# Two-layer graph attention with FFN and two layer norms on eight cores: softmax row sums from ScalarE's accumulator output

## Chip, cores and metric

The kernel runs on all 8 cores of one Trainium2 chip. Each core takes 16 of the 128 graphs and no core talks to another. The metric is the device time in microseconds of the slowest core.

## What is computed

`x` is [128, 64, 256]: 128 graphs of 64 nodes with 256 features. `adj` is one 64x64 adjacency matrix for all of them. All is fp32.

```python
def _gat_heads(x, adj, W, a):            # W: [H,F,O], a: [H,2O]
    Wh = einsum('bnf,hfo->bhno', x, W)
    f1 = einsum('bhno,ho->bhn', Wh, a[:, :O]); f2 = einsum('bhno,ho->bhn', Wh, a[:, O:])
    e = f1[:, :, :, None] + f2[:, :, None, :]
    e = where(e > 0, e, 0.01 * e)
    e = where(adj[None, None] > 0, e, -1e9)
    attn = softmax(e, axis=-1)           # rows of 64
    return einsum('bhnm,bhmo->bhno', attn, Wh)

h = elu(_gat_heads(x, adj, W_heads, a_heads))       # 4 heads of 256: h is [B, N, 1024]
out = elu(_gat_heads(h, adj, W_out[None], a_out[None])[:, 0])
y = relu(out @ w1 + b1) @ w2 + b2 + out
result = layernorm(x + layernorm(y) * gamma + beta)
```

## The kernel before

A core's 16 graphs are 1,024 rows: 8 tiles of 128 rows (two graphs each), in 4 chunks of two tiles. The products that need fp32 precision are split: an operand is held as a rounded high part (a ScalarE copy, `copy` at L405) and a low part (a subtraction on VectorE or GpSimd, written POOL here), and TensorE multiplies high by high, high by low and low by high.

**Layer 1** works by units, `UNITS = ((0, 1), (1, 1), (2, 2), (4, 2), (6, 2))`: first tile and number of tiles, 4 heads each. Units 0 and 1 are chunk 0; they are the units in `ACT_SHIFTS`. For unit u: TensorE adds up the scores in PSUM (`score_spread`), the leaky relu and the row maxima follow (`maxima_1`, negated, L798), then `exp_1`. For the units 0 and 1 this is 4 ScalarE activations of 128x64, one for each head, with the negated maximum as bias (L436); for the others VectorE or GpSimd subtracts the maxima first and one activation takes 128x512 (L440). Then VectorE has `sums_1` (L809), `inverse_z1` (L815) and `scale_1` (L821), and TensorE transposes the result (`att_transpose`, L1234). In chunk 0 the features are projected first (`first_product`), copied by ScalarE (`xw_copy`), and multiplied by the attention (`first_attend`, L1264); the transposed attention of tile 0 is copied by ScalarE (`pt_copy`, tile `att0T`), that of tile 1 by VectorE (L828). Later chunks attend first (`attend`) and project behind it (`head_high`, `head_low`). Elu takes ScalarE (`h_exps` L480, `h_ramp` L485) and VectorE (`h_finish` L847); then `h_high` (ScalarE) and `h_low` (GpSimd) split h, and `project_high` and `project_low` (L1316, L1317, L1322) multiply it by W_out.

**Layer 2** works by runs of tiles, `RUNS = ((0, 2), (2, 2), (4, 2), (6, 1), (7, 1))`. For run j: the row products with a_out on VectorE (`score_sum_2`, an operation with an accumulator output, L762), `spread_g2` (L852), the scores on TensorE (`score_spread_2`, L1341), `scores_2` on ScalarE (L507), `maxima_2` on VectorE (L859), and `exp_2` (L520). The block-diagonal tile `att2` is zero outside its two 64x64 blocks, so `exp_2` has two activations of 64x64 for each tile: one on partitions 0 to 63, one on 64 to 127. Behind it come, on TensorE, `att2_transpose` (L1349), on ScalarE the copy `pt2_copy` (tile `att2T`), on TensorE `attend_2` (L1358). On VectorE come `sums_2` (L866), over the whole 128 columns of each `att2` tile, and `inverse_z2` (L872); its result is the scale of the elu (`o_exps` L533, `o_finish` L885). Then follow the FFN (`ffn_in` L1383, `relu` L569 and L574, `ffn_out` L1405) and the two layer norms, mostly on VectorE.

Every engine has its order written out by hand as a list of such calls; engines wait for each other with semaphores only. On VectorE `sums_1(0)`, `sums_1(1)` and each `sums_2(j)` stand in this list, not always next to the reciprocal that they feed. The semaphore `nm1` counts sum and reciprocal of every unit (`N_STEPS = 2` each); `sm2[j]` counts maximum and sum of run j. TensorE's list interleaves layer 1 of later chunks with layer 2 of earlier ones, from the first projection until about 91 us.

Of the kernel before, what the change touches and what calls it, by code (L numbers as in the profile page):

```python
# [9 lines left out]
ACT = mybir.ActivationFunctionType  # L10
X = mybir.AxisListType.X
# [4 lines left out]
BIG = float(2.0 ** 100)  # L16
ALPHA = 0.01
EPS = 1e-5
N_STEPS = 2
UNITS = ((0, 1), (1, 1), (2, 2), (4, 2), (6, 2))  # L20
UNIT_BANKS = (6, 4, 5, 6, 6)

# [8 lines left out]
ACT_SHIFTS = (0, 1)  # L31


def build(nc, x_nodes, x_cols, x_rows, W_first, W, W_last_t, W_out, w12, a_rows, rows3, out_rows, out):
# [11 lines left out]
    with ExitStack() as ctx:  # L46
        def sb(name, shape, dt=F32):
            return ctx.enter_context(nc.sbuf_tensor(name, [P] + shape, dt))[:]

        def sem(name):  # L50
            return ctx.enter_context(nc.semaphore(name))
# [33 lines left out]
        e1_all = e1_flat.rearrange("p (j m) -> p j m", m=N)  # L85
# [10 lines left out]
        nmx1, z1 = (sb(n, [TILES * HD]) for n in ("nmx1", "z1"))  # L96
# [12 lines left out]
        diag2, e2_all = sb("diag2", [TILES, N]), sb("e2_all", [TILES, N])  # L109
        nmx2, z2, rz2 = (sb(n, [TILES]) for n in ("nmx2", "z2", "rz2"))  # L110
        att2, att2T = sb("att2", [TILES, P]), sb("att2T", [TILES, P])
# [25 lines left out]
        f_done, f_out, s_done, leaky, sm1, exp1 = (sem(n) for n in ("f_done", "f_out", "s_done", "leaky", "sm1", "exp1"))  # L137
# [7 lines left out]
        diag2_ready, s2_done, leaky2, exp2, z2_ready, pt2_done, pt2_out = (sem(n) for n in ("diag2_ready", "s2_done", "leaky2", "exp2", "z2_ready", "pt2_done", "pt2_out"))  # L145
        sm2, ln1, ln2 = ([sem(f"{n}_{j}") for j in range(len(RUNS))] for n in ("sm2", "ln1", "ln2"))
# [3 lines left out]
        inv1_done, inv2_done, nm1 = (sem(n) for n in ("inv1_done", "inv2_done", "nm1"))  # L150

        def unit_tiles(u):
            return slice(UNITS[u][0], sum(UNITS[u]))
# [8 lines left out]
        def heads_of(x, u):  # L162

            t = unit_tiles(u)
            return x[:, t.start * HD:t.stop * HD]
# [14 lines left out]
        def shifts_of(u):  # L180

            return shifted[u in POOL_SHIFTS], sum((v in POOL_SHIFTS) == (u in POOL_SHIFTS) and v not in ACT_SHIFTS for v in range(u + 1))
# [5 lines left out]
        def steps_1(u, n):  # L188

            return sum(1 if v in F1_ON_PE else 3 for v in range(u)) + n - 2 * (u in F1_ON_PE)  # L190

        def pt_read(u):

            return (pt_first[u], 4) if u < T else (pt_lo, 2 * (u - T + 1))

        def run_tiles(j):
            return slice(RUNS[j][0], sum(RUNS[j]))
# [203 lines left out]
        def _(act):  # L401
            s_ = nc.scalar
# [26 lines left out]

            def exp_1(u):  # L430

                e, nmx = heads_of(e1_all, u), heads_of(nmx1, u)
                if u in ACT_SHIFTS:
                    act.wait_ge(sm1, steps_1(u, 3))
                    for j in range(UNITS[u][1] * HD):
                        last = s_.activation(e[:, j], e[:, j], ACT.Exp, bias=nmx[:, j:j + 1])  # L436
                    last.then_inc(exp1, 1)
                else:
                    act.wait_ge(*shifts_of(u))
                    s_.activation(e, e, ACT.Exp).then_inc(exp1, 1)  # L440
# [69 lines left out]
            def exp_2(j):  # L510

                act.wait_ge(sm2[j], 1)
                if j == 0:
                    act.wait_ge(s_zero, 2)
                r = run_tiles(j)
                for t in range(r.start, r.stop):
                    for b in range(2):

                        n = slice(b * N, (b + 1) * N)
                        last = s_.activation(att2[n, t, n], e2_all[n, t], ACT.Exp, bias=nmx2[n, t:t + 1])  # L520
                last.then_inc(exp2, 1)

            def pt2_copy(j):
# [63 lines left out]
            wo_high(0)  # L587
            scores_low(1)
            exp_1(0)
            exp_1(1)  # L590
            x_high(1)
            pt_copy()
# [119 lines left out]
        def _(dve):  # L712
            v_ = nc.vector
# [65 lines left out]
            def scores_1(u):  # L779

                k, e = UNITS[u][1] * HD, heads_of(e1_all, u)
                psum = ps[:, UNIT_BANKS[u], 0:k * N].rearrange("p (j m) -> p j m", m=N)
                dve.wait_ge(s_done, u + 1)
                v_.tensor_add(e, psum, f_of(u, 0).unsqueeze(2).broadcast_to([P, k, N])).then_inc(sm1, 1)
# [7 lines left out]
            def maxima_1(u):  # L792

                if u in F1_ON_PE:
                    dve.wait_ge(leaky, u + 1)
                else:
                    dve.wait_ge(sm1, steps_1(u, 2))
                v_.tensor_reduce(heads_of(nmx1, u), heads_of(e1_all, u), axis=X, op=ALU.max, negate=True).then_inc(sm1, 1)  # L798

            def less_max_1(u):  # L800

                k, e, nmx = UNITS[u][1] * HD, heads_of(e1_all, u), heads_of(nmx1, u)
                dve.wait_ge(sm1, steps_1(u, 3))
                v_.tensor_add(e, e, nmx.unsqueeze(2).broadcast_to([P, k, N])).then_inc(shifted[0], 1)

            def sums_1(u):

                dve.wait_ge(exp1, u + 1)
                v_.reduce_sum(heads_of(z1, u), heads_of(e1_all, u), axis=X).then_inc(nm1, 1)  # L809

            def inverse_z1(u):

                z = heads_of(z1, u)
                dve.wait_ge(nm1, N_STEPS * u + 1)
                v_.reciprocal(z, z).then_inc(nm1, 1)  # L815

            def scale_1(u):

                k, e, z = UNITS[u][1] * HD, heads_of(e1_all, u), heads_of(z1, u)
                dve.wait_ge(nm1, N_STEPS * (u + 1))  # L820
                v_.tensor_mul(e, e, z.unsqueeze(2).broadcast_to([P, k, N])).then_inc(scaled, 1)  # L821

            def pt_copy():
# [15 lines left out]
            def y_low(c, ft):  # L839

                dve.wait_ge(y_hi_s, y_count(c, ft))
                v_.tensor_sub(y_place(Y_lo, ft), y_psum(ft), y_place(Y_hi, ft).bitcast(F32)).then_inc(y_lo_s, T)  # L842

            def h_finish(c, h):

                dve.wait_ge(h_min, HD * c + h + 1)
                v_.scalar_tensor_tensor(h_full[:, h], h_full[:, h], -1.0, ps[:, h], ALU.mult, ALU.max).then_inc(h_elu, 1)  # L847

            def spread_g2(j):
                r, k = run_tiles(j), RUNS[j][1]  # L850
                dve.wait_ge(g2_out, r.stop)
                v_.tensor_mul(diag2[:, r], ident64.unsqueeze(1).broadcast_to([P, k, N]),  # L852
                              g_all[:, r, 1:2].broadcast_to([P, k, N])).then_inc(diag2_ready, 1)
# [4 lines left out]
                dve.wait_ge(leaky2, j + 1)  # L858
                v_.tensor_reduce(nmx2[:, r], e2_all[:, r], axis=X, op=ALU.max, negate=True).then_inc(sm2[j], 1)  # L859

            def sums_2(j):

                r = run_tiles(j)

                dve.wait_ge(exp2, j + 1)
                v_.reduce_sum(z2[:, r], att2[:, r], axis=X).then_inc(sm2[j], 1)  # L866

            def inverse_z2(j):

                r = run_tiles(j)  # L870
                dve.wait_ge(sm2[j], 2)
                v_.reciprocal(rz2[:, r], z2[:, r]).then_inc(z2_ready, 1)  # L872

            def o_minimum(j):
# [57 lines left out]
            def stats_1(j):  # L932
                if SUM_ON_PE[j]:
                    dve.wait_ge(ff_done, j + 1)

                    v_.memset(spare[:, 3 * j + 2:3 * j + 3], 0.0).then_inc(ln1[j], 1)
                else:

                    dve.wait_ge(ln1[j], 1)
                partial_statistics(j, ln1[j], ffn_sum(j), st1)  # L940
# [15 lines left out]
            def residual_1(j):  # L956
                r = run_tiles(j)

                dve.wait_ge(ln1[j], 5 - (j in ROOT_1))
                if j in ROOT_1:  # L960
                    dve.wait_ge(inv1_v, ROOT_1.index(j) + 1)
                else:
                    dve.wait_ge(inv1_done, j + 1)
                dve.wait_ge(xb_done, 1)
                for t in range(r.start, r.stop):
                    last = v_.scalar_tensor_tensor(xr[:, t], z_all[:, t], rs1[:, t:t + 1], xr[:, t], ALU.mult, ALU.add)  # L966
                last.then_inc(ln1[j], 1)
# [9 lines left out]
            def eps_2(j):  # L977
                add_eps(j, ln2[j], 0, mv2, ve2)
# [34 lines left out]
            maxima_1(0)  # L1013
            maxima_1(1)
            scores_1(2)
            sums_1(0)
            inverse_z1(0)
            leaky_1(2)
            scale_1(0)
            maxima_1(2)  # L1020
            sums_1(1)
            inverse_z1(1)
            scale_1(1)
            less_max_1(2)
# [33 lines left out]
            maxima_2(0)  # L1058
            y_low(2, 0)
            less_max_1(4)  # L1060
            sums_2(0)
            y_low(2, 1)
            inverse_z2(0)
            o_minimum(0)
# [16 lines left out]
            stats_1(0)  # L1081
            join_1(0)
            h_finish(2, 3)
            sums_2(1)
            y_low(3, 0)
            inverse_z2(1)
            y_low(3, 1)
# [18 lines left out]
            shift_2(0)  # L1106
            h_finish(3, 3)
            stats_1(1)
            sums_2(2)
            inverse_z2(2)  # L1110
            join_1(1)
            o_minimum(2)
# [6 lines left out]
            maxima_2(3)  # L1119
            score_sum_2(3, 1, 1)  # L1120
            residual_1(1)
            sums_2(3)
            spread_g2(4)
            score_sum_2(3, 1, 0)
            inverse_z2(3)
# [2 lines left out]
            join_2(1)  # L1128
            o_minimum(3)
            o_finish(3)  # L1130
            sums_2(4)
            eps_2(1)
            add_out(2)
            inverse_z2(4)
# [531 lines left out]
```

## Time and profile before

| | us |
|---|---|
| times of two runs | 108.95 and 120.98 (median 114.97) |
| the profiled execution's own time | 109.27 |
| its span on the slowest core | 107.5 (cores 106.1 to 107.5) |
| busy: TensorE | 98.3 (91%) |
| busy: VectorE | 82.5 (77%) |
| busy: ScalarE | 79.4 (74%) |
| busy: GpSimd | 57.7 (54%) |

In the run of 120.98 us some cores had a lower clock, which happens to this program now and then and has nothing to do with its text; the profiled execution is an undisturbed one. Rows are those of core 4, the slowest. Times count from the first instruction. PE is TensorE's matmul side, PEld its weight loads, DVE is VectorE, ACT is ScalarE, POOL is GpSimd. In a timeline row the first number is the start, the second the time until the end of the last of its instructions; in brackets stands how long the engine had been idle before it and what ended that. The duration of one instruction includes its latency, so instructions of one engine overlap, and their step (start to start) is shorter than a duration.

### The profile page before, as it was taken

To read this page: it belongs to the slowest core of one execution; us is meant where nothing else is said; L and a number is where in the kernel's file an instruction comes from. 1 tells how busy PE (TensorE), PEld (TensorE's weight loads), DVE (VectorE), ACT (ScalarE), POOL (GpSimd) and SP (SyncE) were. 2 spreads that over 40 slices of the span, in tenths; PEclk is the share of its full clock that TensorE was granted. 3 is DMA by queue.
4 is the path that set the end of the run, shared out by engine and by line. 5 is a ranking of instruction groups with operands and counts; after the bars stand their busy time and mean duration, and the time that the engine had idled before them with its cause. 6 is when DMAs were issued, how large, how long until landed. Compare 5 with 4: busy or idle time off the path is not lost. (4 is left out here: it accounts for less than half of the span.)

```text
span 107.5 us, 2085 instructions; the slowest of 8 cores (106.1 to 107.5 us)
## 1 busy us (share of the span) xinstructions
PE 98.3 (91%) x702; PEld 90.7 (84%) x702; DVE 82.5 (77%) x247; ACT 79.4 (74%) x168; POOL 57.7 (54%) x51
## 2 busy tenths in 40 slices
PE   4997999999999999999999999999999999899600
PEld 4997987999699999799999999999999998669200
DVE  3593467985988869799684599793996799987991
ACT  4240829799998989898459999868798766848860
POOL 4123708259789899569304469952087870056000
PEclk9999999999999999999999999999999999999997
DMA  3979999995000000000000000000000002000025
GB/s 62 192 213 343 308 345 318 335 362 218 12 0 0 9 0 0 0 6 0 0 0 0 0 6 0 0 0 0 0 9 3 0 0 101 0 0 6 0 113 180
DMA packets 3195, 8.44 MB, mean 79 GB/s; under 512 B 360, under 2 KB 624, under 8 KB 2928
## 3 DMA queue, kind: packets, MB, share of 16 engines
q1 hardware_dynamic: 3168, 8.29, 24.2%
q8 instruction: 6, 0.10, 0.4%
q14 instruction: 5, 0.04, 0.1%
q10 hardware_dynamic: 16, 0.01, 0.1%
HBM read 7.25 MB, written 1.05 MB: 77 GB/s over the span
## 5 line engine op out<-in xcount | busy, mean ns | idle before, releaser
L327 POOL TENSOR_TENSOR h_lo<-h_full,h_hi 128x512 fp32r<-128x512 f32 x16 | 21.0, 1321 | 18.9 <-ACT h_hi L405 17.6
L1316 PE MATMUL ps<-Wo_hi,h_hi 128*128 128x256 f32 x64 | 17.0, 293 | 0.2 <-ACT h_hi L405 0.2
L1317 PE MATMUL ps<-Wo_lo,h_hi 128*128 128x256 f32 x64 | 16.3, 282 | 0.0
L1289 PE MATMUL ps<-Y_hi,W_hi 128*128 128x256 f32 x48 | 12.7, 293 | 0.0
L1316 PEld LDWEIGHTS ps<-Wo_hi,h_hi 128*128 128x128 f32 x64 | 12.1, 188 | 0.4 <-issue 0.4
L847 DVE SCALAR_TENSOR_TENSOR h_full<-h_full,ps 128x512 f32<-128x512 f32 x16 | 10.8, 684 | 2.0 <-ACT h_full L485 1.7
L1290 PE MATMUL ps<-Y_hi,W_lo 128*128 128x256 f32 x48 | 12.2, 282 | 0.0
L1317 PEld LDWEIGHTS ps<-Wo_lo,h_hi 128*128 128x128 f32 x64 | 12.1, 189 | 0.1
L1322 PE MATMUL ps<-Wo_hi,h_lo 128*128 128x256 f32 x64 | 11.9, 290 | 0.0
L480 ACT ACTIVATE h_full<-ps 128x512 f32<-128x512 f32 x16 | 9.4, 595 | 3.1 <-PE ps L1297 3.0
L485 ACT ACTIVATE h_full<-h_full,ones 128x512 f32<-128x512 f32 x16 | 11.4, 721 | 0.2
L405 ACT ACTIVATE h_hi<-h_full 128x512 fp32r<-128x512 f32 x16 | 9.9, 624 | 0.4 <-DVE h_full L847 0.4
L1322 PEld LDWEIGHTS ps<-Wo_hi,h_lo 128*128 128x128 f32 x64 | 9.4, 189 | 0.1
L1289 PEld LDWEIGHTS ps<-Y_hi,W_hi 128*128 128x128 f32 x48 | 9.1, 189 | 0.1
L1290 PEld LDWEIGHTS ps<-Y_hi,W_lo 128*128 128x128 f32 x48 | 9.1, 189 | 0.1
L300 POOL TENSOR_TENSOR Wo_lo<-place_Wo,Wo_hi 128x512 fp32r<-128x512 f32 x4 | 5.1, 1286 | 6.7 <-ACT Wo_hi L405 6.7
L295 POOL TENSOR_TENSOR W_lo<-place_W,W_hi 128x512 fp32r<-128x512 f32 x4 | 4.3, 1092 | 7.4 <-ACT W_hi L405 7.4
L842 DVE TENSOR_TENSOR Y_lo<-ps,Y_hi 128x1024 fp32r<-128x1024 f32 x6 | 7.3, 1222 | 1.2 <-ACT Y_hi L405 1.2
L1405 PE MATMUL ps<-w_sb,place_W 128*128 128x256 f32 x32 | 8.0, 388 | 0.1
L1383 PE MATMUL ps<-place_xT,w_sb 128*128 128x256 f32 (+1 forms) x40 | 7.9, 340 | 0.0
L1297 PE MATMUL ps<-Y_lo,W_hi 128*128 128x256 f32 x48 | 7.8, 285 | 0.0
L307 POOL TENSOR_TENSOR x_lo<-place_x,x_hi 128x1024 fp32r<-128x1024 f32 x3 | 7.6, 2531 | 0.0
(141 smaller groups left out, 285.5 us busy)
## 6 DMA issues: line engine op xcount, KB each, us to landing
place_x<-in_x_nodes SPq DMA_DIRECT2D x3, 512.0 KB, 13.2
place_xT<-in_x_cols SPq DMA_DIRECT2D x4, 256.0 KB, 9.7
place_Wo<-in_W_out SPq DMA_DIRECT2D x1, 1024.0 KB, 10.9
xr<-in_x_rows SPq DMA_DIRECT2D x1, 1024.0 KB, 17.8
place_W<-in_W SPq DMA_DIRECT2D x3, 256.0 KB, 7.4
out<-xr SPq DMA_DIRECT2D x3, 256.0 KB, 2.0
w_sb<-in_w SPq DMA_DIRECT2D x1, 512.0 KB, 14.3
rows_sb<-in_rows SPq DMA_DIRECT2D x1, 384.0 KB, 14.7
```

Source lines behind the costliest of these rows:

```text
L327: g_.tensor_sub(h_lo[:, h], h_full[:, h], h_hi[:, h].bitcast(F32)).then_inc(h_lo_s, 1)
L405: return s_.activation(dst, src, ACT.Copy)
L480: s_.activation(h_full[:, h], ps[:, h], ACT.Exp).then_inc(h_exp, 1)
L485: s_.activation(h_full[:, h], h_full[:, h], ACT.Relu, bias=ones[:, 0:1], scale=-1.0).then_inc(h_min, 1)
L847: v_.scalar_tensor_tensor(h_full[:, h], h_full[:, h], -1.0, ps[:, h], ALU.mult, ALU.max).then_inc(h_elu, 1)
L1289: mm(place, W_hi[:, h, ft, o], Y_hi[:, ft, h], start=ft == 0 and ot == 0, stop=False)
L1290: mm(place, W_lo[:, h, ft, o], Y_hi[:, ft, h], start=False, stop=False)
L1316: mm(place, h_hi[:, h, n], Wo_hi[:, h * OT + i], start=h == 0 and i == 0, stop=False)
L1317: mm(place, h_hi[:, h, n], Wo_lo[:, h * OT + i], start=False, stop=False)
L1322: ins = mm(ps[:, 4 + t, 0:WC], h_lo[:, h, n], Wo_hi[:, h * OT + i], start=False, stop=h == HD - 1 and i == OT - 1)
L1383: ins = mm(h1_place(j, ft), w1_sb[:, ot, ft * P:(ft + 1) * P], oT[:, r, ot], start=ot == 0, stop=ot == OT - 1)
L1405: ins = mm(ps[:, FFN_BANKS[j], i * O:(i + 1) * O], h1[:, t, ft], w2_sb[:, ft], start=ft == 0 and not SUM_ON_PE[j], stop=ft == FT - 1)
```

## The change

The activations of `exp_1(0)`, `exp_1(1)` and of every `exp_2` get an accumulator output (`accum_out`): the sum of what an instruction writes along its row, one number for each partition. `exp_1` writes it to its head's column of `z1`, `exp_2` to the tile's column of `z2`, on the partitions of its block. `sums_1` is no longer called for the units 0 and 1, and `sums_2` is gone; for the units 2 to 4 of layer 1 `sums_1` stays. `inverse_z1` of the units 0 and 1 waits for `exp1`, and `inverse_z2` for `exp2`. `z_steps` counts the new steps of `nm1`. No call changes its place in the lists.

```diff
@@ exp_1
-                e, nmx = heads_of(e1_all, u), heads_of(nmx1, u)
+                e, nmx, z = heads_of(e1_all, u), heads_of(nmx1, u), heads_of(z1, u)
...
-                        last = s_.activation(e[:, j], e[:, j], ACT.Exp, bias=nmx[:, j:j + 1])
+                        last = s_.activation(e[:, j], e[:, j], ACT.Exp, bias=nmx[:, j:j + 1], accum_out=z[:, j:j + 1])
@@ exp_2
-                        last = s_.activation(att2[n, t, n], e2_all[n, t], ACT.Exp, bias=nmx2[n, t:t + 1])
+                        last = s_.activation(att2[n, t, n], e2_all[n, t], ACT.Exp, bias=nmx2[n, t:t + 1],
+                                             accum_out=z2[n, t:t + 1])
@@ nm1 is counted by a new function
+        def z_steps(u, n):
+
+            return sum(1 if v in ACT_SHIFTS else 2 for v in range(u)) + n - (u in ACT_SHIFTS)
@@ inverse_z1 and scale_1
-                dve.wait_ge(nm1, N_STEPS * u + 1)
+                if u in ACT_SHIFTS:
+                    dve.wait_ge(exp1, u + 1)
+                else:
+                    dve.wait_ge(nm1, z_steps(u, 1))
...
-                dve.wait_ge(nm1, N_STEPS * (u + 1))
+                dve.wait_ge(nm1, z_steps(u, 2))
@@ sums_2 is gone, inverse_z2
-                v_.reduce_sum(z2[:, r], att2[:, r], axis=X).then_inc(sm2[j], 1)
...
-                dve.wait_ge(sm2[j], 2)
+                dve.wait_ge(exp2, j + 1)
                 v_.reciprocal(rz2[:, r], z2[:, r]).then_inc(z2_ready, 1)
@@ VectorE's list: these calls are left out, each at its place
-            sums_1(0)
...
-            sums_1(1)
...
-            sums_2(0)
...
-            sums_2(1)
...
-            sums_2(2)
...
-            sums_2(3)
...
-            sums_2(4)
```

## Rows read from the trace of the kernel before

**Rows 1.** Table by stages: stretch, its length, busy us of each engine, clock, DMA.
```profile
29.00:50.00 21.00, 21.00 (x171) 20.23 (x170) 18.26 (x32) 19.69 (x36) 17.93 (x13) 1.00 0.01 2
...
70.00:91.00 21.00, 21.00 (x157) 20.09 (x156) 17.15 (x54) 16.35 (x37) 10.91 (x10) 1.00 0.04 14
```

**Rows 2.** TensorE's waits from 28.5 to 91 us: us, times, longest.
```profile
PE ps L1316 <- ACT h_hi L405: 0.2, 1, 0.2
```

**Rows 3.** Timeline of ScalarE, start of the kernel (start, us, ...).
```profile
16.76 2.01 ACT L436 ACTIVATE e_all<-e_all,nmx 128x64 f32<-128x64 f32 x8
...
20.38 1.16 ACT L405 ACTIVATE att0T<-ps 64x128 f32<-64x128 f32 x4 [0.67 <-PE ps L1234]
```

**Rows 4.** Timeline of TensorE, the same stretch.
```profile
19.05 0.96 PE L1203 MATMUL ps<-score_w,place_xT 128*128 128x8 f32 x8
19.87 0.41 PE L1234 MATMUL ps<-ident,e_all 128*128 128x128 f32 x2
...
28.48 0.36 PE L1316 MATMUL ps<-Wo_hi,h_hi 128*128 128x256 f32 x1 [0.21 <-ACT h_hi L405]
```

**Rows 5.** Groups by line and form: count, busy us, mean ns.
```profile
L866 DVE TENSOR_REDUCE z<-att 128x2 f32<-128x256 f32 x3 | 1.2, 409 | 0.0
...
L809 DVE TENSOR_REDUCE z<-e_all 128x4 f32<-128x256 f32 x2 | 0.8, 412 | 0.0
```

**Rows 6.** Timeline of VectorE: `scale_1(0)`.
```profile
19.34 0.42 DVE L821 TENSOR_TENSOR e_all<-e_all,z 128x256 f32<-128x256 f32 x1
```

**Rows 7.** Bounds for a read: VectorE's accumulator pairs; ScalarE's smallest operations.
```profile
41.88 0.08 DVE L762 DVE_READ_ACCUMULATOR2_ANT g_all<- 128x1 f32 x1
41.88 0.42 DVE L762 CUSTOM_DVE_ANT_0 z_all<-ps,out_rows_sb 128x256 f32<-128x256 f32 x1
...
99.43 0.20 ACT L551 ACTIVATE root_spare<-eps_sb 128x1 f32<-128x1 f32 x1
99.54 0.61 ACT L574 ACTIVATE place_W<-ps,place_W 128x128 f32<-128x128 f32 x2
...
L557 ACT ACTIVATE ve<-mv,eps_sb 128x1 f32<-128x1 f32 x2 | 0.6, 284 | 0.0
```

**Rows 8.** Timelines around `exp_2` of the runs 0, 1 and 2.
```profile
47.86 1.42 ACT L520 ACTIVATE att<-e_all,nmx 64x64 f32<-64x64 f32 x4
...
49.47 0.38 PE L1349 MATMUL ps<-ident,att 128*128 128x128 f32 x2
...
65.42 1.42 ACT L520 ACTIVATE att<-e_all,nmx 64x64 f32<-64x64 f32 x4
...
67.17 0.38 PE L1349 MATMUL ps<-ident,att 128*128 128x128 f32 x2
...
81.06 1.42 ACT L520 ACTIVATE att<-e_all,nmx 64x64 f32<-64x64 f32 x4 [0.28 <-DVE nmx L859]
...
83.66 0.36 ACT L405 ACTIVATE att2T<-ps 128x256 f32<-128x256 f32 x1
...
84.08 1.13 PE L1358 MATMUL ps<-place_Wo,att2T 128*128 128x256 f32 x4
```

**Rows 9.** Timelines of the tail: runs 3 and 4.
```profile
90.15 0.70 ACT L520 ACTIVATE att<-e_all,nmx 64x64 f32<-64x64 f32 x2 [0.29 <-DVE nmx L859]
...
91.74 0.84 ACT L569 ACTIVATE place_W<-ps,place_W 128x256 f32<-128x256 f32 x2
...
93.07 0.70 ACT L520 ACTIVATE att<-e_all,nmx 64x64 f32<-64x64 f32 x2
...
91.13 0.27 PE L1349 MATMUL ps<-ident,att 128*128 128x128 f32 x1
91.64 0.20 PE L1341 MATMUL ps<-mask_b,ident_b 128*128 128x64 bf16 x1 [0.23 <-DVE diag L852]
...
94.46 0.27 PE L1349 MATMUL ps<-ident,att 128*128 128x128 f32 x1
...
93.91 0.28 DVE L866 TENSOR_REDUCE z<-att 128x1 f32<-128x128 f32 x1
```

More of the change, by code:

```diff
@@ L18 @@
 EPS = 1e-5
-N_STEPS = 2
 UNITS = ((0, 1), (1, 1), (2, 2), (4, 2), (6, 2))
@@ L859, in maxima_2, with inverse_z2 @@
                 v_.tensor_reduce(nmx2[:, r], e2_all[:, r], axis=X, op=ALU.max, negate=True).then_inc(sm2[j], 1)
-            def sums_2(j):
+            def inverse_z2(j):
                 r = run_tiles(j)
                 dve.wait_ge(exp2, j + 1)
-                v_.reduce_sum(z2[:, r], att2[:, r], axis=X).then_inc(sm2[j], 1)
-            def inverse_z2(j):
-                r = run_tiles(j)
-                dve.wait_ge(sm2[j], 2)
                 v_.reciprocal(rz2[:, r], z2[:, r]).then_inc(z2_ready, 1)
```

## The prediction

> **What bounds the kernel now.** I read the table by stages first [rows 1]. The reader is to see that TensorE is busy for the whole of the stretch from 29 to 50 us and of that from 70 to 91 us (21.00 of 21.00 each), while VectorE (18.26 and 17.15) and ScalarE (19.69 and 16.35) have gaps. A busy TensorE need not be a fed one, so I then read its list of waits for 28.5 to 91 us [rows 2]: 0.2 us in all, once. For over 60 us TensorE takes its next matmul as soon as it has issued the last. Two things follow. Time taken off VectorE in this stretch is worth nothing by itself. And whatever makes TensorE wait there, in its fixed order, is added to the end, since nothing later gives it back.
>
> Ahead of the stretch the timeline shows another bound [rows 3]. ScalarE waits 0.67 us for the transposes of unit 0, starts `pt_copy` at 20.38, and no later row of its timeline shows idle time before `h_high(0, 0)`, for which TensorE has waited when it takes its first projection at 28.48 [rows 3, 4]. So the start is set by TensorE's order up to the transposes at 19.87 [rows 4], and by ScalarE's queue after them. Behind 91 us the path alternates between transposes, copies, relus and matmuls [rows 9], and the last operations are VectorE's layer norms.
>
> **What the change removes.** Seven reductions on VectorE: `sums_1(0)` and `sums_1(1)`, 0.41 us each, and five `sums_2`, three of 0.41 over two tiles and two of 0.28 over one [rows 5, 9]: 2 x 0.41 + 3 x 0.41 + 2 x 0.28 = 2.6 us. What each would have to release:
> - `sums_1(0)`: the scale behind it ended at 19.76 [rows 6], and the transposes that want it come at 19.87, right behind eight score terms that TensorE has issued without a pause since 19.05 [rows 4]. TensorE's order sets them, not VectorE. Gain 0. `sums_1(1)` is the same: its transposes come behind `first_product(3)` in TensorE's list.
> - `sums_2(0)` to `sums_2(2)` lie in the stretch in which TensorE never waits. Gain 0.
> - `sums_2(3)` stands ahead of `spread_g2(4)`, for which TensorE waited 0.23 us at 91.64 [rows 9]. Without it that spread comes 0.2 us earlier. But the next long piece on the path, `ffn_out(2)`, wants the relu that ScalarE started at 91.74 behind its copy of the transposes of 91.13 and ended at 92.58 [rows 9]; it has nothing to do with the spread. Gain 0.
> - `sums_2(4)` ends at 94.19, and its reciprocal is wanted only by `o_exps(4)`, behind transposes that TensorE takes at 94.46, then a copy and `attend_2(4)` [rows 9]. Gain 0.
>
> The removed wait of `inverse_z2` on `sums_2` becomes one on `exp2`, which `sums_2` had waited for already.
>
> **What it adds.** The trace shows what an accumulator output costs on VectorE: a second instruction of 0.08 us behind the main one [rows 7]. I assume the same split on ScalarE: 8 accumulator reads in `exp_1(0)` and `exp_1(1)`, 16 in `exp_2`. The Trainium skill, "VectorE: DVE Perf Modes", section "Two Vector instructions with no wait between them", says so for VectorE ("two instructions, the main one and an accumulator read"); the pairs in the trace agree, and no run shown so far tells of ScalarE.
>
> Their price r, per read, is not in this trace and is bounded:
> - Below: on VectorE the next instruction starts at the same time as the read (both at 41.88) [rows 7]. So r can be as low as 0.
> - Above: the smallest ScalarE operation with a pointer operand, 128x1, is 0.284 us long [rows 7]. If the read took all of that with nothing over it, r is 0.28.
> - Nearest row: an operation of one element on ScalarE, started at 99.43, lets the next one start at 99.54, though it is 0.20 long [rows 7]. ScalarE overlaps neighbours; also eight exponentials of layer 1 take 2.01 us together, 0.25 each, less than a single 128x1 operation with a pointer [rows 3, 7]. A read is an operation of one element per partition on the same engine, so I take this step: r = 0.11.
>
> The page "ScalarE: Activation LUTs" of the Trainium skill, section "What ACT_TABLE_LOAD costs", has 186 ns for an ACTIVATE without pointer operands before its elements and 93 ns of overlap between neighbours. The measured 0.20 for one element, with 0.11 to the next start, agrees with it [rows 7]. An estimate from that page for a read is 93 ns, and the sum below would be 0.8 us instead of 1.1.
>
> **Where the added time lands.** On ScalarE everything queued behind the exponentials moves; for each place I ask how much room there was until TensorE wants the result. Between the end of a ScalarE operation and the TensorE instruction that takes it lie 0.05 us (copy ending at 84.02, matmul at 84.08) [rows 8].
> 1. Start. Eight reads delay `x_high(1)` and then `pt_copy`, which has 0.67 us of room. From there to `h_high(0, 0)` nothing on ScalarE is idle, so the rest reaches TensorE whole: 8r - 0.67 = 0.21. Queued behind are the copies of heads 2 and 3, `exp_1(2)`, the splits of W_out and x, `h_exps` and `h_high(0, 0)`.
> 2. Run 0. Exponentials end at 47.86 + 1.42 = 49.28, transposes at 49.47 [rows 8]: room 0.19 - 0.05 = 0.14. 4r - 0.14 = 0.30. `y_high(2, 1)` stands behind the exponentials on ScalarE, and VectorE's `y_low(2, 1)` waits for it; that call stood behind `sums_2(0)`, which is gone, and I take it as covered. Without that cover it would cost up to 0.14 more, the part of 4r that this sum leaves out.
> 3. Run 1. End 65.42 + 1.42 = 66.84, transposes 67.17: room 0.28 [rows 8]. 4r - 0.28 = 0.16.
> 4. Run 2. End 82.48; then `h_ramp`, `h_high(3, 2)` and `pt2_copy(2)` follow without a gap up to 84.02, and `attend_2(2)` takes the copy at 84.08, 0.05 behind its end, as one that had waited for it [rows 8]. No room: 4r = 0.44.
> 5. Run 3 (one tile, two reads): end 90.85, transposes 91.13 [rows 9], room 0.23, more than 2r = 0.22. 0.
> 6. Run 4: end 93.77, transposes 94.46 [rows 9], room 0.64. 0.
>
> Sum: 0.21 + 0.30 + 0.16 + 0.44 = 1.11 us, against the profiled execution's own 109.27 us (span 107.5): 110.4. The two times shown are 108.95 and 120.98, so their median of 114.97 is not what this sum stands on; 109.27 lies 0.3% above the lower one. Were the cover of 0.67 us at the start gone, that place would cost 0.88 instead of 0.21.
>
> **Rivals.**
> - A, the reads are free, as on VectorE (r = 0). Nothing is gained and nothing paid: 109.3 us. For it: rows 7. Against it: the shortest step of a ScalarE operation that I found in the trace is the 0.11 of that row.
> - B, the reads are whole operations with nothing over them. This is the slower side, at the same places; it decides from r = 0.16 on, where 0.61 + 0.50 + 0.36 + 0.64 + 0.09 = 2.2 us. At r = 0.20 it is 0.93 + 0.66 + 0.52 + 0.80 + 0.17 = 3.1 (112.4), at r = 0.28 it is 1.57 + 0.98 + 0.84 + 1.12 + 0.33 = 4.8 (114.1). For it: the exponentials of layer 2 alternate between the lower and the upper 64 partitions and take 1.42 us for four, 0.36 each, where those of layer 1, of the same 64 columns, take 0.25 [rows 3, 8]; something there makes each wait for the one before, and could make each wait for the read too. Against it: those of layer 1 overlap. The section of the VectorE page named above has a rule of that kind, that an instruction whose operands start in another quadrant of partitions is held until all earlier ones have finished; if ScalarE keeps it, the reads of layer 2 are the ones that are paid in full.
> - C, VectorE's relief counts. All 2.6 us off would be 106.7 us. It would have to come from places where ScalarE or TensorE wait for VectorE; between 28.5 and 91 us TensorE has none [rows 2], and ScalarE's waits before exponentials hang on maxima, 0.28 us at 81.06 [rows 8], ahead of which no reduction was removed.
>
> **How the numbers follow.** Forecast (r from 0.05 to 0.16) 0.47; A 0.20; B (r above 0.16) 0.27; C 0.04; 0.02 for the rest. The likeliest gives 110.4, by itself 109.4 to 111.4. The range goes down to 108.8 (A, with a span as short as in the lower time shown) and up to 112.8 (r = 0.22), which leaves out the costly half of B and C. What a measurement here can tell from no change is about 2%, or 2.2 us: slower than that is B with a little of the forecast's upper end, 0.28; faster is C, 0.04; within, 0.68.
>
> **What would show it.** Right: two instructions per exponential on ScalarE, 24 reads in all; the eight of layer 1 go from 2.01 to about 2.9 us; four of layer 2 from 1.42 to about 1.9; TensorE gets waits on `att2` or `att2T` at the runs 0, 1 and 2; the last stretch keeps its length. Wrong: no wait of TensorE in the middle although the reads cost 0.1 (then the room was more than the rows show), exponentials of layer 2 that take 2.5 us (B), or TensorE's stretch from 28.5 starting earlier than before (C).

## The result, and the profile after

| | before | changed |
|---|---|---|
| median of all its runs | 109.14 us (108.43 to 120.98, 10 runs) | 110.6 us (110.13 to 111.36, 11 runs) |
| ratio | 1 | 1.0167, 95% interval 1.0128 to 1.0206 |
| profiled execution, its own time | 109.27 us | 110.29 us |
| its span on the slowest core | 107.5 us | 108.0 us |
| busy VectorE / ScalarE | 82.5 / 79.4 us | 80.1 / 81.6 us |

The change makes the kernel slower, by 1.8 us in the ratio (1.67% of 109.1) and by 1.0 us from one profiled execution to the other. VectorE's busy time fell by 2.4 us and nothing came of it. Here and below, ratios and spans leave out the executions in which some cores ran at a visibly lower clock, as in that of 120.98 us, while medians of the device time are over all executions.

The slowest core of the changed kernel is core 0, that of the rows of before was core 4. The cores do not start alike, so I compare times counted from the first exponential of layer 1: it starts at 16.76 us in [rows 3] and at 16.22 here.

The groups by line and form (count | busy us, mean ns | idle before) show what was added:

```profile
L523 ACT ACTIVATION_READ_ACCUMULATOR att<-e_all,nmx 64x1 f32 x16 | 3.0, 187 | 0.0
L439 ACT ACTIVATE e_all<-e_all,nmx 128x64 f32<-128x64 f32 x8 | 2.7, 334 | 0.0
L439 ACT ACTIVATION_READ_ACCUMULATOR e_all<-e_all,nmx 128x1 f32 x8 | 1.5, 187 | 0.0
```

These are 8 + 16 = 24 reads of 0.187 us. Their price is not this duration but what they add to the step. The timeline of ScalarE at the start of the changed kernel, which answers to [rows 3]:

```profile
16.22 0.34 ACT L439 ACTIVATE e_all<-e_all,nmx 128x64 f32<-128x64 f32 x1
16.46 0.19 ACT L439 ACTIVATION_READ_ACCUMULATOR e_all<-e_all,nmx 128x1 f32 x1
16.55 0.34 ACT L439 ACTIVATE e_all<-e_all,nmx 128x64 f32<-128x64 f32 x1
...
18.78 0.19 ACT L439 ACTIVATION_READ_ACCUMULATOR e_all<-e_all,nmx 128x1 f32 x1
18.88 1.04 ACT L408 ACTIVATE x_hi<-place_x 128x1024 fp32r<-128x1024 f32 x1
19.82 0.84 ACT L408 ACTIVATE att0T<-ps 64x128 f32<-64x128 f32 x3
```

A read starts 0.24 us after its exponential, where the next exponential started before, and the next one follows 0.09 later: r = 0.093 in layer 1 (from 16.22 to 18.88 are 2.66 us for eight pairs, 0.33 each; the eight exponentials of before had a step of 0.24). The copy `pt_copy` starts 19.82 - 16.22 = 3.60 us after the first exponential, in [rows 3] 20.38 - 16.76 = 3.62: the start lost nothing.

Run 0 of layer 2, the answer to the first lines of [rows 8]:

```profile
47.39 0.35 ACT L523 ACTIVATE att<-e_all,nmx 64x64 f32<-64x64 f32 x1
47.62 0.20 ACT L523 ACTIVATION_READ_ACCUMULATOR att<-e_all,nmx 64x1 f32 x1
47.84 0.35 ACT L523 ACTIVATE att<-e_all,nmx 64x64 f32<-64x64 f32 x1
...
48.99 0.18 ACT L523 ACTIVATION_READ_ACCUMULATOR att<-e_all,nmx 64x1 f32 x1
...
48.88 0.28 PE L1310 MATMUL ps<-Wo_lo,h_hi 128*128 128x256 f32 x1
49.23 0.44 PE L1342 MATMUL ps<-ident,att 128*128 128x128 f32 x2
```

From the first exponential to the end of the last read it is 1.78 us, where the exponentials took 1.42. TensorE issued its last projection at 48.88, would have gone on at 49.00, and takes the transposes at 49.23, 0.06 after that read. That is the wait of 0.23 us that the prediction placed here. Run 2, timelines of TensorE and ScalarE:

```profile
82.49 0.28 PE L1310 MATMUL ps<-Wo_lo,h_hi 128*128 128x256 f32 x1
82.87 0.44 PE L1342 MATMUL ps<-ident,att 128*128 128x128 f32 x2
...
84.00 0.36 ACT L408 ACTIVATE att2T<-ps 128x256 f32<-128x256 f32 x1
...
84.41 1.13 PE L1351 MATMUL ps<-place_Wo,att2T 128*128 128x256 f32 x4
```

The last projection starts at 82.49 and the transposes at 82.87, so TensorE waits 0.26 us there; the copy ends at 84.36 and `attend_2(2)` starts 0.05 behind it, as before.

And the tail, TensorE's timeline around run 3, which answers to [rows 9]:

```profile
91.49 0.29 PE L1342 MATMUL ps<-ident,att 128*128 128x128 f32 x1
91.80 0.20 PE L1334 MATMUL ps<-mask_b,ident_b 128*128 128x64 bf16 x1
...
93.01 0.48 PE L1398 MATMUL ps<-w_sb,place_W 128*128 128x256 f32 x1 [0.17 <-ACT place_W L573]
```

The wait for `spread_g2(4)` is shorter by 0.2 us (0.31 us from the transposes to the spread's matmul, 0.51 before), and `ffn_out(2)` waits for its relu instead: 1.52 us from the transposes to it, 1.50 before. So this gain was given back, as forecast. The row of `ffn_out(2)` in the kernel before:

```profile
92.63 0.48 PE L1405 MATMUL ps<-w_sb,place_W 128*128 128x256 f32 x1
```

**Which list of waits shows it.** TensorE's waits in the changed kernel, first of its matmuls from 28 to 91 us, which is the view of [rows 2], then of its weight loads from 28 to 92 us:

```profile
PE ps L1309 <- ACT h_hi L408: 0.2, 1, 0.2
```

```profile
PEld ps L1342 <- ACT att L523: 0.8, 3, 0.3
PEld ps L1334 <- DVE diag L859: 0.6, 2, 0.4
PEld ps L1309 <- issue: 0.4, 1, 0.4
PEld ps L1335 <- issue: 0.2, 1, 0.2
```

The matmul list is the same as before the change, although three new waits lie in that stretch. The modelled end of a matmul reaches 0.28 us past its start, at a step of 0.12, and covers them. In the steps between matmul starts they stand plainly: into the transposes of the runs 0, 1 and 2 the step is 0.35, 0.22 and 0.38 us, where it was 0.12 to 0.13. The weight loads of the kernel before, from 28.5 to 91 us:

```profile
PEld ps L1316 <- issue: 0.4, 1, 0.4
PEld ps L1341 <- DVE diag L852: 0.4, 1, 0.4
PEld ps L1342 <- issue: 0.2, 1, 0.2
```

The weight loads show more than the matmuls, but they are no measure either. Of the three waits for `att` in the changed kernel, two are those of the runs 0 and 2 (0.28 and 0.30 us); that of run 1 (0.14) is too short for this list, and the third (0.20, at 91.45) belongs to run 3, whose matmul still comes 0.22 behind the one before it, as before the change. The wait of 0.36 us for `diag`, at 43.85 in the kernel before, lies under matmuls with a step of 0.43 and delays none. So [rows 2] could not have borne out "TensorE never waits". The steps could: that claim held, but the row I gave for it does not show it.

Added up from the starts in both traces (median over the eight cores, counted from each core's first exponential), this is where the changed kernel falls behind:

| place | before | changed | behind by |
|---|---|---|---|
| `pt_copy` | 3.62 | 3.62 | 0.00 |
| first projection | 11.72 | 11.72 | 0.00 |
| exponentials of run 0 | 31.10 | 31.21 | 0.11 |
| transposes of run 0 | 32.71 | 33.05 | 0.34 |
| exponentials of run 1 | 48.65 | 49.06 | 0.41 |
| transposes of run 1 | 50.40 | 50.90 | 0.50 |
| exponentials of run 2 | 64.29 | 64.86 | 0.57 |
| transposes of run 2 | 65.87 | 66.70 | 0.83 |
| `attend_2(2)` | 67.31 | 68.24 | 0.93 |
| transposes of run 4 | 77.70 | 78.64 | 0.94 |
| end | 90.74 | 91.74 | 1.00 |

### The profile page after: what moved, and what is told of

It reads as the page before. It is cut to its first block and busy times, and to the rows that moved or that the text cites. A ratio compares the mean times of both kernels' runs of the same rounds, so it can differ in the third digit from the quotient of the medians.

```text
span 107.6 us, 2102 instructions; the slowest of 8 cores (107.0 to 108.0 us)
## 1 busy us (share of the span) xinstructions
PE 98.5 (92%) x702; PEld 90.7 (84%) x702; DVE 80.1 (75%) x240; ACT 81.6 (76%) x192; POOL 57.7 (54%) x51
## 3 DMA queue, kind: packets, MB, share of 16 engines
HBM read 7.25 MB, written 1.05 MB: 77 GB/s over the span
```

## The experiments

My theory P is that of the prediction with r measured: a delay counts where it exceeds the room at the runs 0, 1 and 2, and VectorE's relief counts nowhere. Its rivals: V, VectorE's relief hides a part of a larger cost; S, the start pays for its eight reads in full.

The device time is that of the slowest of eight cores, and one core alone often takes 1 to 2 us longer than the others. The spans of all cores are steadier, so each row also has their median over all cores, and in brackets the number of executions that this median and the ratio stand on. Compare within a group: each group ran on one chip.

| kernel | device us, median | ratio to before (95%) | core span, median (runs) |
|---|---|---|---|
| before | 109.44 | 1 | 106.6 (12) |
| the changed kernel again | 111.08 | 1.0164 (1.0103 to 1.0225) | 107.5 (5) |
| layer 1 only | 109.6 | 1.0016 (0.9973 to 1.006) | 106.6 (9) |
| layer 2 only | 110.5 | 1.0116 (1.0065 to 1.0167) | 107.4 (5) |
| changed, with dead reductions | 111.5 | none given | 107.6 (2) |
| | | | |
| before | 110.19 | 1 | 106.4 (4) |
| before without sums | 110.05 | 1.0019 (0.9914 to 1.0125) | 106.5 (4) |
| before with 24 small operations | 111.47 | 1.0119 (0.9985 to 1.0253) | 107.6 (3) |
| changed, halves outermost | 110.24 | 1.0011 (0.9885 to 1.0137) | 106.7 (3) |
| layer 1 only, doubled | 110.98 | 1.0102 (1.0014 to 1.0191) | 107.6 (4) |
| | | | |
| before | 110.44 | 1 | 106.8 (11) |
| before, halves outermost | 110.69 | none given | 106.8 (1) |
| layer 2 only, halves outermost | 110.63 | 1.0063 (1.0012 to 1.0113) | 107.0 (9) |
| run 2 only | 110.86 | 1.0053 (0.9988 to 1.0119) | 107.3 (6) |

**The changed kernel again**, with no edit, on the chip of the next three.

> The changed kernel once more, as the anchor of this chip. Theory P (places): the reads cost 0.09 us each on ScalarE, only what exceeds the room at the runs 0, 1 and 2 of layer 2 reaches the end (0.24 + 0.10 + 0.38 us at 0.095 per read, plus 0.1 at the first head_low): 0.8 to 1.1 us over the kernel before, ratio 1.007 to 1.011. Rival V (masking): VectorE's relief gives back a part of a larger cost of about 2 us. The times of the first comparison said 1.0167; if that stands here, theory P is short by 0.7 us and something outside of these places pays.

Ratio 1.0164, core span 106.6 to 107.5. The trace falls behind at the same places (0.36 at the transposes of run 0, 0.47 and 0.80 at those of the runs 1 and 2, 0.95 at the end). So the path gives 0.9 to 1.0 us, and the ratio 1.8: theory P accounts for the spans and is short by 0.8 us in the device time. Of these 0.8 us, 0.3 lie outside the spans: the device time exceeds the longest span by 1.9 us in the mean before and by 2.2 with the change. The rest is in single cores. The view of the cores of this kernel's profiled execution (its own time 111.25 us):

```profile
core 4: 107.3 us, clock 0.981
core 5: 109.5 us, clock 0.971
core 6: 106.8 us, clock 0.987
```

Core 5 alone sets the time, over 2 us above the cores beside it. Whether the change makes such cores likelier was not settled: on the second chip the kernel before has them as well (its longest core was 108.0 in the median, against 107.2 on the first). Nor do the reads by themselves set the part outside the spans: it is 1.8 us in both executions that count of the kernel with dead reductions and 1.9 in the mean of the one with 24 small operations, and 2.2 in the kernel without sums, which has no read. In the first comparison it was larger still: 2.6 us in the mean of the changed kernel (2.1 to 3.2), against 1.8 in the profiled execution of before.

**Layer 1 only**, as an edit of the changed kernel:

```diff
             def exp_2(j):
...
-                                             accum_out=z2[n, t:t + 1])
...
+            sums_2(0)
...
+            sums_2(4)
```

> Accumulator outputs in layer 1 alone (8 reads); sums_2 stays. Theory P: 8 x 0.093 = 0.74 us against 0.67 us of room ahead of pt_copy: 0 to 0.1 us slower, ratio 1.000 to 1.002. Rival S (the start pays all of it): 0.74 us, ratio 1.007.

1.0016 and 106.6 against 106.6. The first projection comes as early as before (0.00 in the aligned traces), so the start pays nothing and rival S is out. The eight reads are not quite free: the trace is 0.13 us behind from the exponentials of run 0 to the transposes of run 4, which comes with the stop described in the last section, and 0.24 at the end.

**Layer 2 only**, as an edit of the changed kernel:

```diff
-                        last = s_.activation(e[:, j], e[:, j], ACT.Exp, bias=nmx[:, j:j + 1], accum_out=z[:, j:j + 1])
+                        last = s_.activation(e[:, j], e[:, j], ACT.Exp, bias=nmx[:, j:j + 1])
...
+            sums_1(0)
...
+            sums_1(1)
```

> Accumulator outputs in layer 2 alone (16 reads); sums_1(0) and sums_1(1) stay. Theory P: nearly the whole loss of the change, 0.8 to 1.0 us, ratio 1.007 to 1.010. Rival S: what is left of the whole change when 0.74 us are taken off it.

1.0116, and 107.4 against 106.6: nearly the whole loss lies in the 16 reads of layer 2. The aligned traces add up: `attend_2(2)` is 0.82 us behind with layer 2 alone and 0.13 with layer 1 alone, and 0.93 with both.

**The changed kernel with dead reductions.** `dead_sums_1` and `dead_sums_2` sum the same tiles at the same places of VectorE's list, into tiles that nobody reads.

```diff
+            def dead_sums_2(j):
+                r = run_tiles(j)
+                dve.wait_ge(exp2, j + 1)
+                v_.reduce_sum(dead2[:, r], att2[:, r], axis=X)
```

> The changed kernel with the seven reductions put back at their old places on VectorE, into tiles that nobody reads. Theory P: VectorE's 2.6 us are worth nothing, the time is that of the changed kernel within 0.2 us. Rival V (VectorE's relief hides a part of the cost): up to 2.6 us slower than the changed kernel, and at least 0.5.

107.6 against 107.5 of the changed kernel, from two executions. In its profiled execution it ends 1.28 us behind the kernel before, so 0.28 behind the changed one: at the transposes of run 2 the two differ by 0.15, the rest is behind 91 us. VectorE's relief is worth 0.1 to 0.3 us once the reads are there. That is above my 0.2 and far from the 0.5 of rival V.

**Before without sums.** The row sums of chunk 0 and of layer 2 are left out, and constants stand in for them.

```diff
+            def unit_sums():
+                v_.memset(z1, 64.0)
+                v_.memset(z2, 64.0)
...
-            sums_1(0)
...
-            sums_2(4)
```

> The kernel before without the seven reductions and without accumulator outputs: the row sums of chunk 0 and of layer 2 are left out, constants stand in for them. Theory P (VectorE's time is worth nothing ahead of 91 us): the span is that of the kernel before, 106.6 us in the median core, within 0.2. Rival V: up to 2.6 us shorter. The 0.25 us by which the dead reductions lengthened the changed kernel says that a relief of up to 0.3 us may show.

1.0019 and 106.5 against 106.4; its profiled execution ends 0.04 us later than that of before. All seven reductions taken off VectorE, with nothing put in their place, bring nothing. The ratio alone, with its interval of over 1% to either side, could not say so; the spans and the trace do, and they settle what the change could have gained on the path: zero.

**Before with 24 small operations.** All reductions stay; behind each exponential stands a ScalarE copy of one element.

```diff
                         last = s_.activation(e[:, j], e[:, j], ACT.Exp, bias=nmx[:, j:j + 1])
+                        last = s_.activation(dose[:, 4 * u + j:4 * u + j + 1], eps_sb, ACT.Copy)
...
                         last = s_.activation(att2[n, t, n], e2_all[n, t], ACT.Exp, bias=nmx2[n, t:t + 1])
+                        last = s_.activation(dose[n, 8 + t:9 + t], eps_sb[n], ACT.Copy)
```

> The kernel before, with all its reductions, plus one ScalarE copy of one element per partition behind each of the 24 exponentials, at the places where the changed kernel has its accumulator reads. Theory P (a read is an operation of one element like another, 0.09 us): the median core is 0.8 to 1.1 us longer than before, as in the changed kernel with dead reductions (107.7). Rival R (a read costs more than an ordinary small operation, or what it writes matters): clearly less than that.

Its core span of 107.6 against 106.4 is 1.2 us more, just above the 0.8 to 1.1 that were expected. Its groups (core 6) and its timeline (core 0):

```profile
L522 ACT ACTIVATE dose<-eps_sb 64x1 f32<-64x1 f32 x16 | 3.0, 186 | 0.0
L437 ACT ACTIVATE dose<-eps_sb 128x1 f32<-128x1 f32 x8 | 1.5, 190 | 0.0
```

```profile
15.58 0.34 ACT L436 ACTIVATE e_all<-e_all,nmx 128x64 f32<-128x64 f32 x1
15.82 0.19 ACT L437 ACTIVATE dose<-eps_sb 128x1 f32<-128x1 f32 x1
15.91 0.34 ACT L436 ACTIVATE e_all<-e_all,nmx 128x64 f32<-128x64 f32 x1
```

Same duration, same step, and it falls behind at the same places (0.35 at the transposes of run 0, 0.51 and 0.86 at those of the runs 1 and 2, 1.22 at the end, where the kernel with dead reductions has 1.28). On this path a read costs what an ordinary operation of one element costs, so rival R is out, and what delays the path is the time on ScalarE.

**The changed kernel, halves outermost.**

```diff
-                for t in range(r.start, r.stop):
-                    for b in range(2):
+                for b in range(2):
+                    for t in range(r.start, r.stop):
```

> The changed kernel with the two loops of exp_2 swapped: both tiles on partitions 0 to 63, then both on 64 to 127, so that a run of two tiles changes halves once and not three times. If changing halves is what keeps these exponentials apart (step 0.45 against 0.33 in layer 1), four of them with their reads take about 1.55 us, not 1.79, and the waits at the runs 0, 1 and 2 shrink by 0.24 us each as far as they are there: median core 106.8 to 107.0, against 107.4 of the changed kernel. If the halves have nothing to do with it: 1.79 and 107.4.

Timeline of ScalarE, run 0, core 5:

```profile
47.28 0.34 ACT L523 ACTIVATE att<-e_all,nmx 64x64 f32<-64x64 f32 x1
47.52 0.20 ACT L523 ACTIVATION_READ_ACCUMULATOR att<-e_all,nmx 64x1 f32 x1
47.62 0.35 ACT L523 ACTIVATE att<-e_all,nmx 64x64 f32<-64x64 f32 x1
...
48.06 0.34 ACT L523 ACTIVATE att<-e_all,nmx 64x64 f32<-64x64 f32 x1
...
48.41 0.33 ACT L523 ACTIVATE att<-e_all,nmx 64x64 f32<-64x64 f32 x1
48.64 0.18 ACT L523 ACTIVATION_READ_ACCUMULATOR att<-e_all,nmx 64x1 f32 x1
```

Within a half the step is 0.34 us; at the change of halves it is 0.44. The four pairs end after 1.54 us, not 1.78. The transposes of run 0 are 0.11 behind before, those of the runs 1 and 2 are 0.15 and 0.17, the end 0.40, and the core span is 106.7 against 106.4. Swapping two loops wins back some two thirds of the loss in the spans and in the trace; the ratio, with an interval from 0.9885 to 1.0137, can't tell. The waits shrink as the room says they should.

**Layer 1 only, doubled**: the kernel with layer 1 only and a small operation behind each of its eight reads.

```diff
                         last = s_.activation(e[:, j], e[:, j], ACT.Exp, bias=nmx[:, j:j + 1], accum_out=z[:, j:j + 1])
+                        last = s_.activation(dose[:, 4 * u + j:4 * u + j + 1], eps_sb, ACT.Copy)
```

> Accumulator outputs in layer 1 alone, and a ScalarE copy of one element behind each of these 8 exponentials besides. Theory P (the room ahead of pt_copy is 0.67 us and what exceeds it reaches the end whole): 16 x 0.093 - 0.67 = 0.8 us more than before, median core 107.4; pt_copy starts 0.8 us later. Rival S0 (the start has more room, or gives it back later): 106.6 as with layer 1 alone.

Timeline of ScalarE (core 4), and a line of the waits of TensorE's weight loads from 21 to 92 us:

```profile
17.25 0.34 ACT L440 ACTIVATE e_all<-e_all,nmx 128x64 f32<-128x64 f32 x1
...
20.65 1.05 ACT L409 ACTIVATE x_hi<-place_x 128x1024 fp32r<-128x1024 f32 x1
21.59 1.15 ACT L409 ACTIVATE att0T<-ps 64x128 f32<-64x128 f32 x4
```

```profile
PEld ps L1270 <- ACT h_full L409: 0.8, 1, 0.8
```

`pt_copy` starts 4.34 us after the first exponential, 0.72 later than before; the first projection comes 0.70 later, and the end 0.84 (core span 107.6 against 106.4). So the start has no second reserve: past its room every tenth on ScalarE reaches the end. The room was 16 x 0.093 - 0.72 = 0.77 us, not 0.67. The trace shows why: `x_high` lasts 1.05 us, but the copy behind it starts after 0.94. I had measured the room from the end of `x_high(1)`; neighbours on ScalarE overlap by 0.1 when nothing is waited for, and the eight reads (0.74) just fit.

**Before, halves outermost**: the same swap of loops in the kernel before.

> The kernel before with the loops of exp_2 swapped, no accumulator outputs. Four exponentials of a run take about 1.18 us, not 1.42 (two pairs that overlap by 0.1). TensorE had no wait there, so nothing is gained: median core 106.5 to 106.6. Rival G (the shorter exponentials let pt2_copy(2) and attend_2(2) come earlier): 106.3.

Only one of its timed executions counts, with a core span of 106.8, as before; the time is inconclusive. The trace (ScalarE and TensorE, core 4) shows a small thing that I had not expected:

```profile
80.17 1.18 ACT L520 ACTIVATE att<-e_all,nmx 64x64 f32<-64x64 f32 x4 [0.28 <-DVE nmx L859]
...
82.53 0.36 ACT L405 ACTIVATE att2T<-ps 128x256 f32<-128x256 f32 x1
...
83.15 1.02 PE L1358 MATMUL ps<-place_Wo,att2T 128*128 128x256 f32 x4
```

Four exponentials take 1.18 us, and `attend_2(2)` no longer comes 0.06 behind the copy but 0.26: TensorE now sets it. Its start moved up by 0.04 us against the transposes of run 2, and its four matmuls take 1.02, where those of [rows 8] took 1.13. The next exponentials come 0.17 us earlier than before and the end 0.05, so rival G has a gain in the middle that the end hardly keeps. So in the kernel before the copy had bound `attend_2(2)`: "no room" was right, to 0.15 us.

**Layer 2 only, halves outermost.**

> Accumulator outputs in layer 2 alone, with the swapped loops; sums_1 stays. Of the swapped kernel's 0.25 us over the kernel before, about 0.1 came from layer 1 (the first head_low) and 0.13 from run 2: median core 106.6 to 106.7, so the best form of the change, and no faster than before. Rival G: faster than the kernel before, 106.4 or less.

107.0 against 106.8, ratio 1.0063 (1.0012 to 1.0113): twice the 0.1 us that were expected, with `attend_2(2)` 0.21 us behind and the end 0.47. What was to be the best form of the change in layer 2 is slower than the kernel before, and layer 1 alone was level with it. No run gave a version that beats it.

**Run 2 only**: accumulator outputs where `j` is 2, `sums_2` elsewhere.

```diff
+                        if j in ACC_RUNS:
+                            last = s_.activation(..., accum_out=z2[n, t:t + 1])
...
-            sums_2(2)
```

> Accumulator outputs in run 2 of layer 2 alone (4 reads), loops as in the change. Theory P (no room there): 4 x 0.098 = 0.39 us, of which 0.1 shows at the transposes of run 2 and the rest at attend_2(2): median core 106.9 to 107.0. Rival Q (the room at the copy is as large as at the transposes, 0.1 to 0.15 us): 106.8.

`attend_2(2)` is 0.37 us behind before, the end 0.44, the core span 107.3 against 106.8 (106.9 to 107.0 were expected). Four reads cost their full 0.38 here: no room, as forecast; rival Q is out. How they split was expected wrongly: 0.27 us show at the transposes of run 2 already, not 0.1, and 0.10 more at `attend_2(2)`. The exponentials end only 0.16 us ahead of these transposes, so there was little room there too.

## Why the prediction was right or wrong

- **The device time.** 110.6 us lies in the range, 0.2 from the forecast. This is luck in part: before came out at 109.14, not 109.27, and the loss is 1.8 us (1.4 to 2.2), where 1.1 was forecast. The chances gave most to "within 2%", and 1.67% is within 2%; but the interval excludes no change, so this is a measured loss and not a tie.
- **The step that failed** is the last one, the conversion of the path into device time. I set the sum of one core's path against the device time as if the slowest of eight moved by the same amount. It put what lies between the two at no change, without a reason. The path moved by 1.0 us in the aligned traces and by 0.9 in the core spans, against 1.1 forecast; the device time moved by 1.8. The other 0.8 is in single slow cores and outside the spans. The one execution of before had both (cores from 106.1 to 107.5, and 1.8 us outside the longest), but could not show how they vary. Why the changed kernel has more of it stays open.
- **The price of a read**: forecast 0.11, bounds 0 and 0.28. Measured 0.093 in layer 1 and (1.78 - 1.42) / 4 = 0.09 to 0.10 in layer 2. The estimate of 93 ns from the page "ScalarE: Activation LUTs" of the Trainium skill, section "What ACT_TABLE_LOAD costs", was nearer than my row; the trace agrees with it, with 0.093 in layer 1. The ordinary small operations show that the reasoning (a read is an operation of one element) was right. Rival A (free) is out: VectorE's overlap of its reads does not carry over. Rival B is out too.
- **Start**: forecast 0.21, measured 0.00. The term was mis-sized: at r = 0.093 it should be 0.07, and the room is 0.77, as the doubled run showed.
- **Run 0**: forecast 0.30; the trace shows 0.34 - 0.11 = 0.23, and with r = 0.095 the same formula gives 0.24. **Run 1**: forecast 0.16, measured 0.50 - 0.41 = 0.09, formula 0.10. **Run 2**: forecast 0.44, measured 0.93 - 0.57 = 0.36, formula 0.38, and 0.37 when alone. In layer 2 the rooms were right; the sizes follow r. The cover that I took for `y_low(2, 1)` held too: `attend_2(0)` is 0.40 us behind and the exponentials of run 1 are 0.41.
- **Runs 3 and 4, and the tail**: forecast 0, measured 0.07 from `attend_2(2)` to the end. The gain at `spread_g2(4)` came (0.2 us) and was given back at the relu, as forecast.
- **Two terms were missing.** One is 0.11 us between the first projection and run 0, discussed below. The other: after each new wait TensorE starts again slowly (two transposes take 0.44 us, 0.38 before), and it falls a further 0.07 behind until the exponentials of the next run, at two runs. Together 0.25 us. That the path's sum came within 0.1 us of the 1.1 forecast is luck: these two and the 0.07 behind `attend_2(2)` nearly made up for a start that was too high by 0.21 and for an r that put the three runs too high by 0.22.
- **VectorE's relief**: forecast 0, and 0.04 us the wrong way when the sums are left out. Rival C is out. With the reads in place it is worth 0.1 to 0.3 us.
- **The reading of [rows 2]** was an error that did no harm, as shown above.

## What to carry to other kernels

An accumulator output on ScalarE is not free: it is one more small operation per instruction, here 0.09 us, so many short activations are a poor place for it, while one reduction on VectorE served four of them. Moving work off an engine pays only if that engine sets a start that another one is waiting for; before costing a move, take the work away without replacement, or read the room at each consumer. Look for TensorE's waits in the steps between matmul starts, not in the busy time of its matmuls; a wait of a weight load is a hint, and may be covered. And a path that is added up on one core is not yet the device time of the slowest of eight: read several executions of the kernel before for what lies between them.

## What the runs showed of the hardware that I had not expected

- **The halves of the partitions.** ScalarE operations whose neighbour works on the other 64 partitions start 0.44 to 0.45 us apart with their reads, those on the same half 0.34; without reads four take 1.42 us alternating and 1.18 in two pairs. The section "Two Vector instructions with no wait between them" of the page "VectorE: DVE Perf Modes" in the Trainium skill has a rule for VectorE, that an instruction which starts in another quadrant (a group of 32 partitions) than the one before it is held until the earlier ones have finished. ScalarE's rows here behave like that: exponentials of 0.35 us that alternate start 0.36 apart. On ScalarE this is what the rows look like, not a mechanism that was tested by itself. The prediction had this rule in a rival that made the reads of layer 2 dear; the rows agree with the rule, but a read stays on the half of its exponential, so its overlap with it remains.
- **A stop of ScalarE that nothing explains.** The second `y_high` of chunk 1 starts late in both kernels, and later in the changed one. Its line in the timeline of the changed kernel (core 0), and in that of the kernel before (core 4):

```profile
33.47 1.03 ACT L408 ACTIVATE Y_hi<-ps 128x1024 fp32r<-128x1024 f32 x1 [0.82 <-issue]
```

```profile
33.73 1.03 ACT L405 ACTIVATE Y_hi<-ps 128x1024 fp32r<-128x1024 f32 x1 [0.50 <-issue]
```

The idle time is 0.8 us in every kernel with eight more operations in layer 1 (reads or small ones), 0.5 with none (before, layer 2 only) and 0.5 with sixteen (doubled). It goes with the 0.11 us at the first `head_low`, which has no other cause in the trace and is missing where the idle time is 0.5 (layer 2 only is 0.01 behind at the exponentials of run 0). With sixteen it is back at 0.5, so it does not grow with the added work. Whether the number of instructions ahead of it decides, and what ScalarE waits for there, was not tested and stays open.
